# An attention and mixture kernel on eight cores: 32-column value tiles, another beginning and tail, and the first stage's transposes by DMA

## The chip, the cores and the metric

One Trainium2 chip, all 8 cores, no communication between them. The metric is the device time in microseconds of the slowest core; a run's time is that of one execution. 2048 rows of queries belong to each core (batch c // 4, rows from (c % 4) * 2048), and every core computes the keys and values of its whole batch, 8192 rows, for itself.

## The reference, cut to what matters

```python
xn = layernorm(x)                                   # x [2, 8192, 1024]
h  = layernorm(xn) * ln_scale + ln_bias
c_q, c_kv = h @ w_down_q.T, h @ w_down_kv.T          # 1024 -> 512
q, k, v = rope(c_q @ w_up_q.T), rope(c_kv @ w_up_k.T), c_kv @ w_up_v.T   # 16 heads of 64
attn = softmax(q @ k.T / 8) @ v                      # per head, all 8192 keys
s = attn @ w_out.T + xn
u = xn @ base_w.T + base_b + 2 * lora(xn, softmax(xn @ router.T))
out = x + s * silu(u)
```

## The kernel before

The program is written as one list of steps, `ORDER` (put together in lines 105 to 335), and each engine walks through the list and does its own part of every step. So the order of the list is the order of work in every queue: SP issues the loads, GpSimd (POOL) the stores and the casting weight loads, PE the matmuls, DVE and ACT the elementwise work.

**First stage, `_phase1` (line 173).** For each of 64 tiles of 128 rows: SP loads x (f32, 512 KB) into a ring of 12 (`xload`, line 1111); DVE takes statistics (`bn`, two of 128x512, line 780) and aggregates them for four tiles (`agg`, 788); ACT computes the reciprocal root (`rsq`, Ln and Exp, 1030 and 1033), DVE the shift (`nm`, 795); ACT writes the normalized tile in bf16 into a ring of four (`xh`, 1048); PE transposes it in eight blocks of 128x128 into a bank (`xt`, 564), and DVE copies the bank to xhT, the transposed chunk of 512 rows, two of them in turn (819). With the scaled weights (`wscale`: w_dkv on DVE, 807, w_dq on ACT, 1039) PE projects chunk i - 2 (`ckv` for all 16 chunks, `cq` for the first four; four groups of eight matmuls, 578), and ACT evicts with the bias (1060, 1066). That bias comes from `beta`: w.T @ ln_bias, 32 f32 matmuls of one column for each weight (552). The up-projections of the first head pair for chunk i - 3 follow in the same loop (`kp`, `qp`, `v`, `rot`, `qrot`; lines 598 to 628, on DVE 830 to 862). The first four transposed chunks are also stored for later (`xst`, 1211), and all projected chunks are (`ckvst`, 1219).

The loads start with four x tiles, then w_dkv, four more x tiles, w_dq.

**Attention, `_steps` (line 235).** 8 groups of two heads, 4 query chunks of 512 in each, 64 key blocks of 128: 2048 steps i, a block of 64 steps being one query chunk. Step i on ACT is one exponential over 128x1024 scores of two heads (1082). On PE it is followed by the scores of step i + 2 (`qk`: two matmuls, each with 64 of the 128 rows as contraction, 643 and 645, into one of two double banks). At odd steps comes `av` for two key blocks: four value matmuls of 64 columns, two heads side by side in bank 4 (665), then four matmuls with ones of 32 columns, which sum the denominators in four quarters of bank 5 (674). At even steps but two, PE takes two parts of other work: the builds of the next group's keys, values and queries and, over the first seven groups, the gate network (`lm`, `gmt`, `u`). In the last group there is none of this left, but three matmuls of the output projection (`po`, 739) instead, for chunks whose attention is done.

At the end of a block DVE copies bank 4 and bank 5 (878, 879), PE sums and spreads the denominators (`bc`, f32, 683), DVE copies them and takes the reciprocal in four pieces (884, 890) and multiplies (905). The result goes to HBM (attn_h), in the last group straight into the tile that the output projection reads.

**Tail.** After the last block: the same chain, then the output projection of the last 512 rows, 4 x 2 groups of eight matmuls, each followed by a product with the gate and a sum on DVE (1005, 1009), and a store of 512 KB for every 128 rows from GpSimd (1278). The gate tiles are loaded two ahead (`gein`, 1188).

The exponential of step i waits for its scores, and from i = 6 on also for the accumulation of step i - 6, whose buffer it takes over (lines 1079 to 1081). Lines of the steps: `_phase1` 173 to 232, `_steps` 235 to 314, `_po_parts` 317 to 330, `tensor_program` 533, `vector_program` 756, `scalar_program` 1013, `sync_program` 1098, `gpsimd_program` 1192.

Of the kernel before, what the change touches and what calls it, by code (L numbers as in the profile page):

```python
# [172 lines left out]
def _phase1():  # L173
# [4 lines left out]
    for w in range(2):  # L178
        _use(("beta", w), f"b{w}")
    for t in range(12):  # L180
        yield ("xload", t)
        if t == 3:
            yield ("wload", 1)
        if t == 7:
            yield ("wload", 0)
            yield ("trig", 0)
    for t in range(4):
        yield ("bn", t)
    for st in (("agg", 0), ("rsq", 0), ("nm", 0), ("xh", 0), ("xh", 1)):
        yield st  # L190
# [3 lines left out]
    yield ("beta", 1)  # L194
    yield ("wscale", 1)
    for i in range(1, 19):
        job = _build_job(0, i - 3) if i >= 3 else []
        for j in range(4):
# [15 lines left out]
            if i == 1 and j == 1:  # L214
                yield ("wscale", 0)
                yield ("beta", 0)
# [18 lines left out]
def _steps():  # L235
# [12 lines left out]
    for i in range(NT):  # L248
# [51 lines left out]
        for st in later.pop(i, ()):  # L300
            if st[0] == "po_ready":
# [8 lines left out]
    for p in range(4):  # L310
        yield ("rcp", e, p)
    yield ("aomul", e)
    for part in _po_parts(NCH - 1):
        yield from part


def _po_parts(n):
    out = []
    for j in range(4):
# [3 lines left out]
        if tt + 2 < 16:  # L323
            out[-1].append(("gein", tt + 2))
    if n + 2 < NCH:
        out[-1].append(("atin", n + 2))
# [11 lines left out]
def build_nc():  # L338
# [44 lines left out]
    ones = T("ones", [128, 32], BF16)  # L383
    probs = T("probs", [128, R * 1024], BF16)
# [11 lines left out]
    v0 = T("v0", [128, S], BF16)  # L396
    ffn_loraB = T("ffn_loraB", [64, D], BF16)
# [16 lines left out]
    def xnh(t):  # L414
        o = 24576 + 1024 * (t % 4)
        return arb[:, o:o + 1024]
# [40 lines left out]
    def ge_in(tt):  # L457
        return k0[:, :].bitcast(F32)[:, 2048 * (tt % 2):
                                     2048 * (tt % 2 + 1)]

    def at_buf(n):
        return v0[:, 4096 * (n % 2):4096 * (n % 2 + 1)]
# [4 lines left out]
    def v_res(g):  # L467
        return v1 if g % 2 else v0[:, :]

# [13 lines left out]
    names = (["ph0", "ph1", "wb0", "wb1", "a_ws", "v_bn", "v_agg", "v_nm", "v_ws", "v_c",  # L483
# [839 lines left out]
```

## Time and profile before

| | us |
|---|---|
| three timed runs | 2472.78, 2474.11, 2696.71 |
| median | 2474.11 |
| the profiled execution: its time | 2473.74 |
| the profiled execution: span of its slowest core | 2472.2 |
| spans of the eight cores | 2462.9 to 2472.2 |
| PE, ACT, DVE busy in the slowest core | 2324.7, 2134.5, 1005.1 |

The profile is of the slowest core (core 5). In its rows a start is in us from the span's start, L665 is line 665 of the kernel before, PEld is the weight load of a matmul, "128*64" is the part of the array that a matmul uses (rows of contraction * columns), and the bracket says how long the engine had been idle and what released it. The length of a matmul row runs to the modelled end of its last matmul, so the next group can start before it.

### The profile page before, as it was taken

How to read it: one execution, taken by the hardware profiler on the slowest of the kernel's cores; microseconds unless marked ns; L12 is line 12 of the kernel's file. 1: busy time of each engine (PE TensorE's matmuls, PEld its weight loads, DVE VectorE, ACT ScalarE, POOL GpSimd, SP SyncE). 2: the span in 40 equal slices, each digit the busy share in tenths (PEclk: the TensorE clock that was granted, in tenths of full speed). 3: DMA queues.
4: the chain of work that ended last, by engine and by line, in shares of the span. 5: the costliest groups of instructions: out<-in, count | busy, mean ns of one | idle time of the engine just before them, and what ended most of it. 6: DMA issues, size and time to landing. Idle time of an engine off the chain costs nothing.

```text
span 2472.2 us, 48919 instructions; the slowest of 8 cores (2462.9 to 2472.2 us)
## 1 busy us (share of the span) xinstructions
PE 2324.7 (94%) x17168; PEld 794.9 (32%) x17168; DVE 1005.1 (41%) x1680; ACT 2134.5 (86%) x2299; POOL 98.1 (4%) x164
## 2 busy tenths in 40 slices
PE   5988799999999999999999999999999999989996
PEld 5444333323333323232333233332333233322222
DVE  3578424434344434433343435343434444312223
ACT  2556499999999999898999999999999999999992
POOL 0000100000000000000000000000000000000000
PEclk9999899999999999999999999999999999999997
DMA  8567551222221312222231212221222122232333
GB/s 248 162 190 230 133 110 59 80 67 57 62 71 54 95 46 84 71 54 67 67 97 61 58 50 84 73 64 41 80 63 71 54 67 78 41 93 88 108 95 116
DMA packets 131370, 215.80 MB, mean 87 GB/s; under 512 B 23008, under 2 KB 88032, under 8 KB 129088
## 3 DMA queue, kind: packets, MB, share of 16 engines
q1 hardware_dynamic: 101856, 163.12, 22.1%
q0 software_dynamic: 29280, 49.56, 7.3%
q8 instruction: 147, 2.41, 0.4%
q14 instruction: 87, 0.71, 0.1%
HBM read 178.73 MB, written 41.42 MB: 89 GB/s over the span
## 4 chain that ended last, share of the span: by engine, by line
PE 64%; ACT 20%; issue 7%; DVE 5%; DMA 2%; ACTq 1%; SPq 0%; DVEq 0%; POOL 0%; POOLq 0%
ACT probs L1082 20%; PE ps L643 18%; PE ps L665 16%; PE ps L674 9%; PE ps L624 5%; PE ps L598 4%; PE ps L578 4%; PE ps L739 2%; DVE st_bn L780 2%; PE ps L683 1%; PE ps L715 1%; PE ps L552 1%; PE ps L616 1%; DMA k<-w_dkv_t 1%; PE ps L564 1%
## 5 line engine op out<-in xcount | busy, mean ns | idle before, releaser
L1082 ACT ACTIVATE probs<-ps 128x1024 bf16<-128x1024 f32 x2048 | 1977.0, 1025 | 144.9 <-PE ps L645 68.7
L643 PE MATMUL ps<-qt_d,arena 64*128 64x512 bf16 x1024 | 394.3, 385 | 33.7 <-ACT probs L1082 32.7
L643 PE MATMUL ps<-qt_d,k 64*128 64x512 bf16 x1024 | 395.3, 386 | 18.2 <-ACT probs L1082 16.9
L674 PE MATMUL ps<-probs,ones 128*32 128x512 bf16 x4096 | 410.0, 390 | 0.0
L645 PE MATMUL ps<-qt_d,k 64*128 64x512 bf16 x1024 | 396.5, 388 | 0.0
L645 PE MATMUL ps<-qt_d,arena 64*128 64x512 bf16 x1024 | 396.3, 387 | 0.0
L665 PE MATMUL ps<-probs,arena 128*64 128x512 bf16 x2048 | 319.1, 391 | 0.6 <-ACT probs L1082 0.6
L665 PE MATMUL ps<-probs,v 128*64 128x512 bf16 x2048 | 319.5, 392 | 0.0
L830 DVE TENSOR_TENSOR ab_buf<-ps,trig_r 128x512 bf16<-128x512 f32 x160 | 110.3, 690 | 392.1 <-PE ps L598 292.6
L674 PEld LDWEIGHTS ps<-probs,ones 128*32 128x32 bf16 x4096 | 105.1, 93 | 422.9 <-issue 422.9
L643 PEld LDWEIGHTS ps<-qt_d,arena 64*128 64x128 bf16 x1024 | 94.7, 92 | 308.8 <-issue 298.2
L643 PEld LDWEIGHTS ps<-qt_d,k 64*128 64x128 bf16 x1024 | 94.7, 93 | 285.5 <-issue 271.0
L624 PE MATMUL ps<-wu_d,ckv_in 128*128 128x128 bf16 x2048 | 158.8, 221 | 16.1 <-DVE qt_d L851 16.1
L598 PE MATMUL ps<-ckv_in,wu_d 128*128 128x512 bf16 x512 | 154.8, 384 | 18.6 <-DVE k L851 16.2
L578 PE MATMUL ps<-arena 128*128 128x512 bf16 x640 | 153.5, 388 | 2.1 <-DVE arena L819 2.1
L624 PEld LDWEIGHTS ps<-wu_d,ckv_in 128*128 128x128 bf16 x2048 | 117.7, 98 | 75.5 <-issue 69.1
L950 DVE SCALAR_TENSOR_TENSOR arena<-ps,st_d,ffn_bias 128x512 f32<-128x512 f32 x32 | 24.0, 751 | 233.6 <-PE ps L724 233.6
L890 DVE RECIPROCAL rec_sb<-rec_sb 128x128 f32<-128x128 f32 x128 | 113.0, 921 | 2.6
L966 DVE RECIPROCAL arena<-arena 128x128 f32<-128x128 f32 x128 | 111.2, 917 | 2.6
L665 PEld LDWEIGHTS ps<-probs,v 128*64 128x64 bf16 x2048 | 72.1, 108 | 120.1 <-issue 120.1
L665 PEld LDWEIGHTS ps<-probs,arena 128*64 128x64 bf16 x2048 | 72.1, 108 | 119.2 <-issue 119.2
L832 DVE TENSOR_TENSOR ab_buf<-ps,trig_r 128x512 bf16<-128x512 f32 x160 | 108.8, 680 | 0.0
(96 smaller groups left out, 1673.2 us busy)
## 6 DMA issues: line engine op xcount, KB each, us to landing
ckv_in<-ckv_h SPq DMA_DIRECT2D x112, 512.0 KB, 3.8
arena<-xb SPq DMA_DIRECT2D x80, 512.0 KB, 8.2
trig_r<-trig SPq DMA_DIRECT2D x128, 256.0 KB, 3.0
ge_h<-arena POOLq DMA_DIRECT2D x64, 256.0 KB, 3.9
k<-ge_h SPq DMA_DIRECT2D x16, 1024.0 KB, 6.5
ckv_h<-ckv_in POOLq DMA_DIRECT2D x16, 512.0 KB, 7.8
out<-arena POOLq DMA_DIRECT2D x16, 512.0 KB, 7.1
xnt_h<-arena POOLq DMA_DIRECT2D x4, 1024.0 KB, 8.1
```

The costliest lines, as they stand in the source:

```text
L578: i = pe.matmul(psum(st), w(k)[:, 128 * m:128 * (m + 1)], xhT(cc)[:, 512 * k:512 * (k + 1)], start=(k == 0), stop=(k == 7))
L598: i = pe.matmul(psum(key), wu(g, 0, p), ckv_chunk(g, ch)[:, 512 * p:512 * (p + 1)], start=(p == 0), stop=(p == 3))
L624: i = pe.matmul(psum(key)[:, 128 * j:128 * (j + 1)], ckv_chunk(g, ch)[:, 512 * k + 128 * j: 512 * k + 128 * (j + 1)], wu(g, 1, k), start=( ...
L643: pe.matmul(bank(2 * s), k_res(g)[0:64, 128 * k:128 * (k + 1)], qt(g, 0, 64, c), start=True, stop=True)
L645: pe.matmul(bank(2 * s + 1), k_res(g)[64:128, 128 * k:128 * (k + 1)], qt(g, 64, 128, c), start=True, stop=True).then_inc(SEM[f"s_full{s}"], 1)
L665: pe.matmul(bank(4)[64 * h:64 * (h + 1), :], v_res(g)[:, 128 * (k + t) + 64 * h: 128 * (k + t) + 64 * (h + 1)], prob(2 * j + t, h), start= ...
L674: i = pe.matmul(bank(5)[q:q + 32, :], ones[:, :], prob(2 * j + t, h), start=(k == 0), stop=(k == NK - 2))
L830: v.tensor_tensor(ab(q, 0), psum(key), trig(g, ch, 0), ALU.mult)
L832: v.tensor_tensor(ab(q, 1), psum(key), trig(g, ch, 1), ALU.mult).then_inc(emptied(key)[0], 1)
L890: link(v.reciprocal(rec_sb[:, o], rec_sb[:, o]))
L966: link(v.reciprocal(ffn_r[:, o], ffn_r[:, o]))
L1082: a.activation(probs[:, 1024 * (i % R):1024 * (i % R + 1)], score(i), AF.Exp, scale=0.125).then_inc(SEM[f"s_empty{s}"], 1)
```

## The change

1. `av`: the value matmuls use 32 columns, four for each key block instead of two.
2. First stage: no transposes on PE and no copies on DVE. SP issues a transposing DMA from the normalized tile to xhT (256 KB each, 64 of them). The ring of normalized tiles has six places, normalization runs one tile further ahead, statistics are one tile for each j.
3. Beginning: w_dkv is loaded first, w_dq after four x tiles. Both scalings are on DVE. The second shift uses a bf16 copy of w_dq that GpSimd makes and is computed behind the first projection.
4. Last group and tail: of the last 512 rows' output projection the part over the first 896 of the contraction is done in the first block of the last group (`pp`) and folded into the gate tile (e + product). Behind the last block the remaining 128 are eight matmuls into eight banks, with products and sums split between DVE and GpSimd and a store of 256 KB for each. The last reciprocal is Ln and Exp on ACT, and the last value bank isn't copied but read where it is.
5. The exponential no longer waits for the old accumulation.

```diff
@@ _phase1
+    yield ("wload", 1)
     for t in range(12):
         yield ("xload", t)
         if t == 3:
-            yield ("wload", 1)
-        if t == 7:
             yield ("wload", 0)
             yield ("trig", 0)
+    yield ("wscale", 1)
+    yield ("beta", 1)
     for t in range(4):
         yield ("bn", t)
-    for st in (("agg", 0), ("rsq", 0), ("nm", 0), ("xh", 0), ("xh", 1)):
+    for st in (("agg", 0), ("rsq", 0), ("nm", 0), ("xh", 0), ("xh", 1), ("xh", 2)):
         yield st
     for t in range(4, 8):
         yield ("bn", t)
     yield ("agg", 1)
-    yield ("beta", 1)
-    yield ("wscale", 1)
+    yield ("wscale", 0)
...
-                if t + 2 < 64:
-                    yield ("xh", t + 2)
-                _use(("xt", t), f"t{t % 2}")
+                if t + 3 < 64:
+                    yield ("xh", t + 3)
                 yield ("xt", t)
...
-            if i < 15 and j >= 2:
-                yield ("bn", 4 * i + 2 * j)
-                yield ("bn", 4 * i + 2 * j + 1)
+            if i < 15:
+                yield ("bn", 4 * i + 4 + j)
...
+                    if kind == "cq" and i == 2 and j == 0:
+                        yield ("beta", 0)
@@ _steps
         if i == 7 * 256:
             yield ("wout",)
-            yield ("atin", 0)
-            yield ("atin", 1)
-            yield ("gein", 0)
-            yield ("gein", 1)
+            for st in (("atin", 3), ("gein", 12), ("gein", 13), ("gein", 14),
+                       ("gein", 15), ("atin", 0), ("gein", 0), ("gein", 1)):
+                yield st
+            after(i + 18, ("pp_ready",))
...
-    for p in range(4):
-        yield ("rcp", e, p)
     yield ("aomul", e)
-    for part in _po_parts(NCH - 1):
-        yield from part
+    for q in range(8):
+        yield ("pf", q)
+
+def _pp_parts():
+    out = []
+    for tt in range(12, 16):
+        for h in range(2):
+            out += _parts(("pp", tt, h), f"b{h}", 7)
+    out[-1].append(("atin", 1))
+    return out
@@ tensor_program
-            elif kind == "xt":
-                t = st[1]
-                take(st)
-                pe.wait_ge(SEM["a_xh"], t + 1)
-                for k in range(8):
-                    i = pe.transpose(
-                        bank_bf(t % 2)[:, 128 * k:128 * (k + 1)],
-                        xnh(t)[:, 128 * k:128 * (k + 1)], ident[:, :])
-                give(st, i)
...
                 if m == 0:
-                    pe.wait_ge(*emptied(("xt", 4 * cc + 2)))
-                    pe.wait_ge(*emptied(("xt", 4 * cc + 3)))
+                    for j in range(4):
+                        pe.wait_ge(SEM[f"xtd{4 * (cc % 2) + j}"], 16 * (cc // 2 + 1))
...
                 for t in range(2):
-                    for h in range(2):
+                    for q in range(4):
                         pe.matmul(
-                            bank(4)[64 * h:64 * (h + 1), :],
-                            v_res(g)[:, 128 * (k + t) + 64 * h:
-                                     128 * (k + t) + 64 * (h + 1)],
-                            prob(2 * j + t, h), start=(k + t == 0),
+                            bank(4)[32 * q:32 * (q + 1), :],
+                            v_res(g)[:, 128 * (k + t) + 32 * q:
+                                     128 * (k + t) + 32 * (q + 1)],
+                            prob(2 * j + t, q // 2), start=(k + t == 0),
                             stop=(k + t == NK - 1))
...
+            elif kind == "pf":
+                q = st[1]
+                tt, h = 12 + q // 2, q % 2
...
+                pe.matmul(po_bank(q), ao_sb[:, 128 * (tt - 12):
+                                            128 * (tt - 11)],
+                          wout[:, 7168 + 512 * h:7168 + 512 * (h + 1)],
+                          start=True, stop=True).then_inc(SEM["p_pe"], 1)
@@ vector_program
-                v.tensor_copy(
-                    xhT(cc).rearrange("p (k t) -> p k t", t=512)[
-                        :, :, 128 * j:128 * (j + 1)],
-                    bank_bf(t % 2).rearrange("p (k t) -> p k t", t=128)
-                ).then_inc(emptied(st)[0], 1)
...
+            elif kind == "pf":
+                q = st[1]
...
+                v.wait_ge(SEM["p_pe"], q + 1)
+                v.tensor_tensor(pf_t(q), po_bank(q),
+                                ge[:, 512 * h:512 * (h + 1)],
+                                ALU.mult).then_inc(SEM["v_po"], 1)
+                if q % 2 == 0 or q == 7:
...
+                    v.tensor_tensor(e, pf_t(q), e,
+                                    ALU.add).then_inc(SEM["v_out"], 1)
@@ scalar_program
                 t = st[1]
                 a.wait_ge(SEM["v_nm"], t // 4 + 1)
-                if t >= 4:
-                    a.wait_ge(*full(("xt", t - 4)))
+                if t >= 6:
+                    a.wait_ge(SEM[f"xtd{(t - 6) % 8}"],
+                              16 * ((t - 6) // 8 + 1))
...
-                if i >= R:
-                    a.wait_ge(SEM["av"], (i - R) // 2 + 1)
...
+            elif kind == "bc" and st[1] == NT // NK - 1:
+                a.wait_ge(*full(st))
+                link(a.activation(rec_sb[:, :], psum(st), AF.Ln))
+                a.wait_ge(SEM["a_c"], chain[0])
+                a.activation(rec_sb[:, :], rec_sb[:, :], AF.Exp,
+                             scale=-1.0).then_inc(SEM["a_pf"], 1)
@@ sync_program
+            elif kind == "xt":
+                t = st[1]
+                cc, j = divmod(t, 4)
+                sp.wait_ge(SEM["a_xh"], t + 1)
+                if j == 0 and cc >= 2:
+                    sp.wait_ge(*full(("cq" if cc < 6 else "ckv", cc - 2, 3)))
+                    if cc < 6:
+                        sp.wait_ge(SEM[f"xst{cc % 2}"], 16 * (cc // 2))
+                sp.dma_start(
+                    out=xhT(cc).rearrange("p (k t) -> p k t", t=512)[
+                        :, :, 128 * j:128 * (j + 1)],
+                    in_=xnh(t), transpose=True).then_inc(SEM[f"xtd{t % 8}"], 16)
@@ gpsimd_program
         wu_load(0)
+        gp.wait_ge(SEM["wb0"], 16)
+        gp.tensor_copy(wbeta, wstage(0)).then_inc(SEM["g_cast"], 1)
...
+            elif kind == "pf" and st[1] in (1, 3, 5):
...
+                gp.tensor_tensor(e, pf_t(q), e,
+                                 ALU.add).then_inc(SEM["p_add"], 1)
```

## Rows read from the trace of the kernel before

**Rows 1.** The page: span, busy time of the engines, weight loads of L674

```profile
span 2472.2 us, 48919 instructions; the slowest of 8 cores (2462.9 to 2472.2 us)
...
PE 2324.7 (94%) x17168; PEld 794.9 (32%) x17168; DVE 1005.1 (41%) x1680; ACT 2134.5 (86%) x2299; POOL 98.1 (4%) x164
...
L674 PEld LDWEIGHTS ps<-probs,ones 128*32 128x32 bf16 x4096 | 105.1, 93 | 422.9 <-issue 422.9
```

**Rows 2.** Timeline of PE: the first score matmul

```profile
293.40 0.37 PE L643 MATMUL ps<-qt_d,k 64*128 64x512 bf16 x1 [1.01 <-DVE k L851]
```

**Rows 3.** Timeline from 2425 to 2473: the last accumulator copies

```profile
2428.84 0.69 DVE L878 COPY av_sb<-ps 128x512 f32<-128x512 f32 x1 [6.73 <-PE ps L674]
```

**Rows 4.** Timeline of PE from 2120 to 2132, attention steps with builds

```profile
2121.07 0.62 PE L665 MATMUL ps<-probs,v 128*64 128x512 bf16 x4
...
2121.62 0.40 PE L674 MATMUL ps<-probs,ones 128*32 128x512 bf16 x4
...
2121.96 0.39 PE L643 MATMUL ps<-qt_d,k 64*128 64x512 bf16 x1
...
2122.28 0.62 PE L624 MATMUL ps<-wu_d,ckv_in 128*128 128x128 bf16 x8
...
2122.83 0.39 PE L643 MATMUL ps<-qt_d,k 64*128 64x512 bf16 x1
```

**Rows 5.** The chain that ended last, first stage (start, length, what)

```profile
25.01 13.78 PE ps L552 x64
38.79 1.73 PE ps L564 x16
...
59.07 5.77 PE ps L578 x16
...
192.64 2.39 DVE st_bn L780 x4
...
205.18 2.39 DVE st_bn L780 x4
...
197.99 1.73 PE ps L578 x8
```

**Rows 6.** Blocks: length, busy PE, PEld, DVE, ACT, POOL, clock, DMA share, GB/s

```profile
370.13:2157.07 1786.94, 1746.77 (x13256) 550.03 (x13254) 730.92 (x1172) 1679.37 (x1791) 60.37 (x105) 1.00 0.22 66
2157.07:2219.82 62.75, 52.31 (x388) 15.19 (x388) 12.19 (x17) 61.14 (x65) 1.61 (x3) 1.00 0.42 107
2219.82:2428.84 209.02, 199.22 (x1346) 56.72 (x1344) 51.40 (x72) 189.97 (x191) 6.40 (x12) 1.00 0.32 100
```

**Rows 7.** Timeline from 2170 to 2180 and of ACT there, no builds

```profile
2174.16 0.37 PE L643 MATMUL ps<-qt_d,arena 64*128 64x512 bf16 x1 [0.41 <-ACT probs L1082]
...
2175.37 0.39 PE L643 MATMUL ps<-qt_d,arena 64*128 64x512 bf16 x1
...
2173.91 1.94 ACT L1082 ACTIVATE probs<-ps 128x1024 bf16<-128x1024 f32 x2
...
2175.92 1.02 ACT L1082 ACTIVATE probs<-ps 128x1024 bf16<-128x1024 f32 x1
```

**Rows 8.** Groups by line, whole span: the copy of the transposes, the gate's exponential

```profile
L819 DVE COPY arena<-ps 128x1024 bf16<-128x1024 bf16 x64 | 43.7, 683 | 35.2 <-PE ps L564 35.2
...
L1095 ACT ACTIVATE arena<-arena 128x512 f32<-128x512 f32 x32 | 20.3, 633 | 0.0
```

**Rows 9.** DMA issues of the whole span: size and median time to landing

```profile
ge_h<-arena POOLq DMA_DIRECT2D x64, 256.0 KB, 3.9
...
identb<-ident SPq DMA_DIRECT2D x1, 32.0 KB, 1.8
```

**Rows 10.** Stretches of the first stage (columns as in rows 6)

```profile
0.00:290.00 290.00, 238.51 (x1619) 144.37 (x1620) 174.07 (x357) 141.28 (x187) 20.11 (x31) 0.99 0.63 193
20.00:40.00 20.00, 14.99 (x78) 15.02 (x79) 6.74 (x17) 8.54 (x13) 0.00 (x0) 1.00 1.01 317
...
175.00:200.00 25.00, 21.58 (x172) 12.36 (x171) 20.34 (x42) 15.32 (x21) 1.50 (x2) 1.00 0.78 234
```

More of the change, by code:

```diff
@@ L300, in _steps @@
         for st in later.pop(i, ()):
-            if st[0] == "po_ready":
+            if st[0] == "pp_ready":
+                queue += _pp_parts()
+            elif st[0] == "po_ready":
                 queue += _po_parts(st[1])
@@ L322, in _po_parts @@
             out += _parts(("po", tt, h), f"b{h}", 8)
-        if tt + 2 < 16:
+        if tt + 2 < 12:
             out[-1].append(("gein", tt + 2))
-    if n + 2 < NCH:
-        out[-1].append(("atin", n + 2))
+    if n == 0:
+        out[-1].append(("atin", 2))
     return out
@@ L468, in v_res @@
         return v1 if g % 2 else v0[:, :]
+    wbeta = probs[:, 0:4096]
     def wstage(w):
@@ L489, in build_nc @@
              [f"xld{i}" for i in range(XR)] +
+             [f"xtd{i}" for i in range(8)] + ["outd2"] +
+             [f"gep{i}" for i in range(12, 16)] +
              [f"{n}{i}" for n in ("sb", "kin", "trg") for i in range(3)] +
@@ L1011, in vector_program @@
                                 ALU.add).then_inc(SEM["v_out"], 1)
+            elif kind == "pp" and st[3] == 6:
+                _, tt, h, _ = st
+                key = st[:3]
+                ge = ge_in(tt)
+                v.wait_ge(*full(key))
+                if h == 0:
+                    v.wait_ge(SEM[f"gep{tt}"], 16)
+                if tt == 12 and h == 0:
+                    v.wait_ge(SEM["v_ge"], 32)
+                else:
+                    v.wait_ge(SEM["pf"], 2 * (tt - 12) + h)
+                v.tensor_tensor(po_t, psum(key),
+                                ge[:, 512 * h:512 * (h + 1)],
+                                ALU.mult).then_inc(emptied(key)[0], 1)
+                v.wait_ge(*emptied(key))
+                e = ge[:, 1024 + 512 * h:1024 + 512 * (h + 1)]
+                v.tensor_tensor(e, po_t, e, ALU.add).then_inc(SEM["pf"], 1)
+            elif kind == "pf":
+                q = st[1]
+                tt, h = 12 + q // 2, q % 2
+                ge = ge_in(tt)
+                if q == 0:
+                    v.wait_ge(SEM["outd0"], 96)
+                    v.wait_ge(SEM["outd1"], 96)
+                v.wait_ge(SEM["p_pe"], q + 1)
+                v.tensor_tensor(pf_t(q), po_bank(q),
+                                ge[:, 512 * h:512 * (h + 1)],
+                                ALU.mult).then_inc(SEM["v_po"], 1)
+                if q % 2 == 0 or q == 7:
+                    v.wait_ge(SEM["v_po"], q + 1)
+                    if q == 0:
+                        v.wait_ge(SEM["pf"], 8)
+                    e = ge[:, 1024 + 512 * h:1024 + 512 * (h + 1)]
+                    v.tensor_tensor(e, pf_t(q), e,
+                                    ALU.add).then_inc(SEM["v_out"], 1)
     def scalar_program(a):
@@ L1064, in scalar_program @@
                 _, cc, m = st
+                if cc == 0 and m == 0:
+                    a.wait_ge(*emptied(("beta", 0)))
                 a.wait_ge(*full(st))
@@ L1189, in sync_program @@
                              in_=ge_h[128 * tt:128 * (tt + 1), :]
-                             ).then_inc(SEM[f"gei{tt % 2}"], 16)
+                             ).then_inc(SEM[f"gep{tt}" if tt >= 12 else
+                                            f"gei{tt % 2}"], 16)
+            elif kind == "pf":
+                q = st[1]
+                tt, h = 12 + q // 2, q % 2
+                if q % 2 == 0 or q == 7:
+                    sp.wait_ge(SEM["v_out"], 24 + (q // 2 + 1 if q < 7 else
+                                                   5))
+                else:
+                    sp.wait_ge(SEM["p_add"], q // 2 + 1)
+                sp.dma_start(out=out_d[128 * tt:128 * (tt + 1),
+                                       512 * h:512 * (h + 1)],
+                             in_=ge_in(tt)[:, 1024 + 512 * h:
+                                           1024 + 512 * (h + 1)]
+                             ).then_inc(SEM["outd2"], 16)
+        sp.wait_ge(SEM["outd2"], 128)
     def gpsimd_program(gp):
```

138 lines of the change are left out of this document (82 added, 56 removed).

## The prediction

> **What bounds the kernel now.** I read the page first, then the timeline of TensorE (PE) in the attention part, then one stretch in which ScalarE (ACT) is the limit, then stretches, lines and DMAs of the first stage, and the tail last.
>
> The page gives a span of 2472.2 us with PE at 94% and ACT at 86% [rows 1]. The execution took 2473.74 us, 1.5 us more than its span; the median of the three timed runs is 2474.11 us. All sums are against the profiled execution.
>
> Three parts follow each other: the first stage up to the first score matmul at 293.4 [rows 2], the attention steps until the last accumulation is copied from 2428.84 on, and a tail of 43.4 us to the end [rows 3].
>
> In the attention part the timeline is a chain without a hole [rows 4]. Reading start to next start: four value matmuls (128*64 tiles) 0.55 us, four denominator matmuls (128*32) 2121.62 to 2121.96, 0.34 us, two score matmuls (64*128) 0.32 us, eight small build matmuls (128*128) 0.55 us. Two or four tiles stream side by side, so the pure streaming of these is 2 x 0.217, 1 x 0.217, 1 x 0.217 and 8 x 0.056 us, where 0.217 is 1.73 us / 8 from the projection matmuls [rows 5]. Each group is longer than that by 0.10 to 0.12 us, and each is followed by one with another tile shape. So a change of shape costs about 0.115 us. A pair of steps has five groups and five such changes.
>
> Is ACT close behind? 27 blocks of 64 steps take 1786.94 us, 66.18 each, 1.034 us per exponential [rows 6]. The block of 62.75 us that follows has no builds. There [rows 7] two exponentials take 1.94 us where one takes 1.02, so ACT repeats every 0.92 us, and yet the one at 2175.92 comes late: its second score matmul began at 2175.37, behind the value and denominator groups, and the exponential followed 0.55 us later. It came 1.21 us, one score pair and both groups, behind the one at 2174.16, which had itself waited for an exponential. So even where ACT seems the limit, one gap in four exponentials is PE's 0.88 us. ACT's own floor is 64 x 0.92 = 58.9 us per block plus about 1 us for the small exponentials of the gate.
>
> **Attention: value tiles of 32 columns (lines 663 to 670).** Four 64-column matmuls per pair of steps become eight of 32 columns. Four of them run side by side as the denominators do, so they are two rounds of 0.217, as before. What goes is the change of shape between values and denominators, since both are 128*32 now: 0.55 + 0.34 becomes about 0.77 us, 0.115 less per pair. Twelve weight loads and matmuls in 0.65 us is 54 ns for each couple; the eight couples of L624 in 0.55 us run at 56 ns plus the change [rows 4], so this is just at a rate the trace shows. 28 blocks x 32 pairs x 0.115 = 103 us at most. The new length of a block would be 66.18 - 3.7 = 62.5 us, above ACT's 60, so PE stays the bound, but not by much; I take 100 us. Bounds: a gain of 108 us (0.12 instead of 0.115), and a loss of 65 us: if the 93 ns of a weight load [rows 1] were exposed once in each of two extra rounds, a pair would gain 0.19 - 0.115 = 0.075 us. In the trace the second round of L665 shows no such exposure, so I stay at the upper side.
>
> The wait of each exponential for an older accumulation (line 1081) goes too. Scores are issued behind that accumulation on PE already, and ACT repeats in 0.92 us with the wait in place: nothing.
>
> **Last group (g = 7).** Its first block is 62.75 us, the other three 209.02, 69.7 each [rows 6], with three output matmuls in every second step. The change puts 56 matmuls of the last 512 rows' projection (all but the last 128 of the contraction) into the first block, in 19 slots. Such a pair costs PE 0.32 + 0.77 + 0.32 + 0.75 (three matmuls and a shape change) = 2.16 us, 41 us for 19, and the other 13 pairs at ACT's 1.86 make 24: 65 us, +2.5. The three others have 22 such pairs each and gain 0.115 on them: about -3 each with the rest. Sum -7 us. The loads that go with it (one more attention tile, four gate tiles of 1 MB) lie in a block with DMA at 0.42 [rows 6] and delay nothing that is near.
>
> **Tail.** Before: copy of two accumulators, the broadcast matmul, a copy, four reciprocals, a product, then 64 matmuls with their products, sums and stores. After: one copy (0.61), the f32 broadcast (1.1 and 0.2 of waits), Ln and Exp on ACT (0.7 + 0.6: the gate's exponential of 128x512 takes 0.63 [rows 8], and one source is in PSUM), one product 0.7, 8 matmuls into eight banks, the first ready 0.4 us later. Then VectorE (DVE) does 8 products and 5 sums at 0.8 us start to start: 10.4 us; the three sums on GpSimd lie beside it. No row shows a GpSimd sum; between nothing and 3 x 2 us behind, I take nothing. Last sum at 2428.84 + 0.6 + 1.3 + 1.5 + 0.8 + 0.4 + 10.4 = 2443.8, and 256 KB land in 3.9 us [rows 9] after 0.4 of issue: 2448. So -24 us, between -16 and -27.
>
> **Beginning.** Before, the shift matmuls of the second weight start at 25.01 when it lands, take 13.78 us in f32, the other shift as long again, and the first projection starts at 59.07 [rows 5]. After, that weight is the first load: 2 MB at 317 GB/s [rows 10] is 6.6 us, landing near 12.5. Its shift runs 12.5 to 26.3. DVE scales the weight meanwhile but then waits for that shift (it is ahead of the statistics in its order), so the first statistics run 26.4 to 31.4 (8 x 0.63), then aggregate, Ln and Exp with the table load of 1.3, the small product: 34.2; three normalizations of 1.18: 37.8, the next Ln and Exp, the fourth: 39.5; its transposition by DMA lands about 4.5 us later: 44. That is -15 us. The second shift is in bf16 now (32 matmuls of one column, at most 0.108 each, 3.5 us) and behind the first projection, waiting for a cast on GpSimd (no row; 4 to 12 us from about 27 on, so it is there by then; what GpSimd has queued behind it, the store of the first transposed chunk, has over 15 us of room). SP's order: the transposition waits for its normalization, and the next x load, which needs the same, is behind it; the wait for the old xhT buffer could hold the x loads, but twelve of them are ahead.
>
> **First stage.** 16 transposes on PE take 1.73 us [rows 5], so each chunk of 512 rows loses 3.46 us on PE, and 4 copies of 0.68 [rows 8] on DVE. In the four first chunks PE is the bound (they also carry the query projection), -13.8 us. Later chunks come every 12.54 us (192.64 to 205.18 [rows 5]), with PE at 21.6 of 25 us, DVE at 20.3, ACT at 15.3 and DMA at 0.78 [rows 10]. Without transposes PE would allow 9.1 us, DVE and ACT 7.7. What is late next is DMA. 232 GB/s x 12.54 us = 2.9 MB per chunk, 9.2 us at the 317 GB/s of the saturated stretch 20 to 40 [rows 10]. Four transpositions of 256 KB at the same price are 0.83 us each, 3.3 together: 12.5 us per chunk, just no gain. No transposing DMA is in the trace. Bounds of one: 0.83 us (as plain bytes), and 14.4 us: the plain load of ident, 32 KB in 128 rows of 256 B, lands in 1.8 us [rows 9], eight times one behind another. The nearest row is plain bytes between large tiles, since transfers are pipelined through 16 engines; with some loss for small pieces I take 1.0 us: nine chunks with x loads behind them at 13.2 (+6), the last three, which load no x, at 9.5 (-9). Sum of the stage: -13.8 + 6 - 9 = -17; the first score matmul comes at 293.4 - 15 - 17 = 261. A check from the totals: 193 GB/s x 290 us = 56 MB [rows 10] is 177 us at 317 GB/s; with 64 us of transpositions, 4 of start and 20 behind the last tile, 265. I take -30 for beginning and stage together.
>
> The Trainium skill has two rules here that disagree. "VectorE: DVE Perf Modes", section "The three transpose paths", gives 1309 ns for one 128x128 block by DMA; eight per tile and 64 tiles would be an estimate of 670 us, by which this change would be much slower (rival a). "Advanced Engine Details and Errata", section "X-Bar Transpose (TRN2)", says that transposing DMAs are as fast as regular ones, which is my sum. No row here decides.
>
> **Sum.** -30 (beginning and stage) - 100 (value tiles) - 7 (last group) - 24 (tail) = -161: 2473.7 - 161 = 2313, which I round to 2315 us.
>
> **Rivals.**
> (a) The transposition by DMA is dear: one stream, its price p in series. First score matmul at 177 + 64p + 24 + 5 = 206 + 64p. The other three parts give back 131 us, so the kernel is even with before at 206 + 64p = 424, p = 3.4 us, and over 2% slower from p = 4.2. At p = 6 it is 590, total 2640; at the far end, 14.4, some 3180. By the 1309 ns of the Trainium skill's "VectorE: DVE Perf Modes", p would be an estimate of 10.5. For it: small blocks land slowly one by one [rows 9], and SP issues all of them in order with its x loads. Against: plain DMAs of 256 KB land in 3.9 us [rows 9], several in flight, and 317 GB/s come of it. Slower: 0.13. A middle price (2 to 3.4 us, time 2385 to 2474): 0.10.
> (b) Weight loads of eight small tiles are not hidden: the 100 us turn into a loss of up to 65: 2313 + 165 = 2478, no change. Against it, L665's two rounds and L624's 56 ns. 0.06.
> (c) ACT becomes the bound in the blocks: block at 64 instead of 62.5, the value tiles give 60 us: 2355. For it: in the quiet block ACT's busy time is 61.14 of 62.75 [rows 6]. Against: its gaps are PE's. 0.14.
>
> **How the numbers follow.** Forecast 0.57 (2270 to 2370), (c) 0.14, (a) middle 0.10, (a) slower 0.13, (b) 0.06. Range 2265 to 2440: it takes in (c) and the lower half of the middle prices; (b) and dear transpositions are left out. Faster by over 2% (under 2425; 2% is about what a measurement of this kernel can tell from no change): 0.57 + 0.14 + 0.07 = 0.78. Within 2%: 0.09. Slower: 0.13.
>
> **What would show it.** Value group to denominators 0.44 and denominators to scores 0.33 in the timeline; blocks near 62.5; exponentials at 0.92 or 0.97 on average; first projection near 44, first score matmul near 261, DMA share near 1 from 100 to 230; one transposition landing in 5 us or less while others are in flight; end 20 us behind the last accumulation. Wrong if value rounds are over 0.25 us, or SP's queue is solid with transposing issues and chunks come in over 15 us.

## The result, and the profile after

The changed kernel takes 2487.95 us (median), the kernel before 2474.3 us beside it: a ratio of 1.0052, with a 95% interval of 1.0036 to 1.0068. It is not 6% faster, as forecast; it is half a per cent slower. The profiled execution took 2485.89 us. Some executions of these programs run longer on part of the cores, at a lower clock; the ratios here leave them out, so they can differ from those of the plain medians.

Read from each trace (us; blocks are 64 steps; "last copy" is the copy of the last accumulator):

| | first projection | first score matmul | 27 blocks with builds | first block of the last group | last copy | span |
|---|---|---|---|---|---|---|
| before | 59.07 | 293.40 | 1786.9 | 62.8 | 2428.84 | 2472.2 |
| forecast | 44 | 261 | 62.5 each | 65 | | |
| after | 54.23 | 412.81 | 1704.0 | 75.4 | 2463.93 | 2484.3 |

The first stage takes 119.4 us more. Attention, from the first score matmul to the last copy, takes 2051.1 us instead of 2135.4 (-84.3), and the tail 20.4 instead of 43.4 (-23.0). Together that is +12.1, the difference of the spans. Attention and tail paid most of what was forecast, and the first stage took it all back. The page says so in its slices already (of the row of digits, each slice is 62.1 us), and two instants put numbers to it; they answer to [rows 1 to 3]:

```profile
span 2484.3 us, 53613 instructions; the slowest of 8 cores (2463.8 to 2484.3 us)
...
PE 2140.1 (86%) x20436; PEld 742.3 (30%) x20720; DVE 976.7 (39%) x1632; ACT 2116.2 (85%) x2293; POOL 103.6 (4%) x164
...
PE   3755456999999999999999989999999999979996
...
PEclk9886778999999999999999999999999999999998
...
DMA  9665767322212231223123221222122122161332
```

```profile
412.81 0.37 PE L665 MATMUL ps<-qt_d,k 64*128 64x512 bf16 x1 [1.01 <-DVE k L882]
```

```profile
2463.93 0.69 DVE L911 COPY den_sb<-ps 128x512 f32<-128x512 f32 x1 [6.71 <-PE ps L696]
```

In slices 2 to 6, 62 to 373 us, nothing is full: PE at 4 to 7 tenths, its clock at 6 to 8, DMA at 5 to 7. That points to a chain of waits, and neither to the matmuls nor to the bandwidth. SyncE (SP) shows it, from 200 to 240 us (start, length, instruction):

```profile
200.79 0.33 SPq L1213 DMA_DIRECT2D trig_r<-trig  x1
201.28 1.24 SPq L1192 DMA_TRANSPOSE arena<-arena  x1
202.61 0.53 SPq L1181 DMA_DIRECT2D arena<-xb  x1
203.23 1.52 SPq L1192 DMA_TRANSPOSE arena<-arena  x1
...
209.31 1.88 SPq L1192 DMA_TRANSPOSE arena<-arena  x1
211.28 0.54 SPq L1181 DMA_DIRECT2D arena<-xb  x1
224.94 0.33 SPq L1213 DMA_DIRECT2D trig_r<-trig  x1
225.42 1.25 SPq L1192 DMA_TRANSPOSE arena<-xnh_more  x1
```

SP starts four transpositions within 8.5 us and then issues nothing from 211.8 to 224.9, for 13 us, though the next tiles are there (ACT normalizes three tiles ahead). The instruction that ends the gap is the load of the next rope table, `trig`. The waits of SP up to 420 us name what it waited for (total, times, longest):

```profile
SPq L1210 <- DVE ab_buf L863: 192.6, 16, 20.2
...
SPq L1187 <- ACT arena L1113: 10.5, 1, 10.5
```

L1210 is the wait for DVE's product with the table that this load overwrites (ring of three: the keys of chunk i - 3). Before, the same wait stood in the same place, over 0 to 300 us:

```profile
SPq L1128 <- DVE ab_buf L832: 184.1, 16, 24.3
```

There it held up x loads only, and twelve of them were ahead. Now the four transpositions of chunk i - 1 stand behind it. The chain of work that ended last closes the circle. This is one chunk of it (L600 is the projection, L620 the keys, L861 and L863 DVE's products, L1213 the table load):

```profile
209.31 7.46 DMA arena<-arena
216.77 0.14 issue
216.91 3.57 PE ps L600 x8
220.48 0.76 PE ps L620 x2
221.24 1.73 PE ps L600 x8
222.97 0.45 PE ps L620 x2
...
223.58 0.10 DVE ab_buf L861
...
224.18 0.69 DVE ab_buf L863
224.94 0.33 SPq L1213
```

The last transposition of a chunk lands, PE projects that chunk and forms the keys of the one before it behind its first matmuls, DVE multiplies them by the table, and only then does SP issue the next transpositions. From one table load to the next it is 8.52 us of issues, 7.46 of flight, 0.14, 7.98 on PE and DVE, 0.05, in all 24.15. These parts stand one behind another; only the rest of the projection and the builds run beside the next issues. And PE, which had been idle for 13 us, starts again at the lower granted clock:

```profile
216.91 3.57 PE L600 MATMUL ps<-arena 128*128 128x512 bf16 x8 [13.09 <-DMA arena<-arena]
...
221.08 1.89 PE L600 MATMUL ps<-arena 128*128 128x512 bf16 x8
```

The granted clock is 0.50 (1.2 GHz) over the first eight matmuls, which take 3.57 us, and 1.00 (2.4 GHz) over the eight that take 1.89. From 200 to 250 us it is 0.73 in the mean (stretch and length; busy PE, PEld, DVE, ACT, POOL; clock, DMA share, GB/s):

```profile
200.00:250.00 50.00, 25.39 (x123) 11.59 (x125) 18.95 (x40) 16.95 (x22) 1.51 (x2) 0.73 0.59 158
486.51:2190.49 1703.98, 1606.68 (x16486) 539.71 (x16708) 730.05 (x1174) 1663.97 (x1790) 60.49 (x105) 0.99 0.23 69
2190.49:2265.93 75.44, 61.53 (x565) 18.33 (x572) 23.26 (x34) 63.51 (x66) 1.62 (x3) 0.93 0.51 156
2265.93:2463.93 198.00, 183.30 (x1704) 55.27 (x1726) 50.82 (x73) 188.55 (x190) 6.42 (x12) 1.00 0.29 91
```

The last three answer to [rows 6]: 63.1 us per block with builds (66.18 before), 75.4 for the first block of the last group (62.75), 66.0 for the others (69.7). Two of the forecast's steps stand in PE's timeline, against [rows 4]: values to denominators 0.44 us, denominators to scores 0.32.

```profile
599.74 0.61 PE L687 MATMUL ps<-probs,v 128*32 128x512 bf16 x8
600.18 0.39 PE L696 MATMUL ps<-probs,ones 128*32 128x512 bf16 x4
600.50 0.39 PE L665 MATMUL ps<-qt_d,k 64*128 64x512 bf16 x1
```

### The profile page after: what moved, and what is told of

Its sections match the earlier page's. It is cut to its first block, busy times and chain, and to the rows that moved or that the text cites. A ratio compares the mean times of both kernels' runs of the same rounds, so it can differ in the third digit from the quotient of the medians.

```text
span 2484.3 us, 53613 instructions; the slowest of 8 cores (2463.8 to 2484.3 us)
## 1 busy us (share of the span) xinstructions
PE 2140.1 (86%) x20436; PEld 742.3 (30%) x20720; DVE 976.7 (39%) x1632; ACT 2116.2 (85%) x2293; POOL 103.6 (4%) x164
## 2 busy tenths in 40 slices
DMA packets 199541, 232.89 MB, mean 94 GB/s; under 512 B 90656, under 2 KB 155680, under 8 KB 197248
## 4 chain that ended last, share of the span: by engine, by line
ACT 61%; PE 14%; issue 11%; DMA 5%; SPq 5%; DVE 3%; ACTq 0%; POOL 0%; DVEq 0%; another core or an unknown queue 0%; POOLq 0%
ACT probs L1146 61%; PE ps L600 4%; SPq L1192 3%; PE ps L665 2%; DMA arena<-arena 2%; PE ps L687 2%; PE ps L705 1%; DMA arena<-xnh_more 1%; SPq L1181 1%; PE ps L620 1%; PE ps L696 1%; DVE rec_sb L922 1%; DVE ab_buf L863 1%; PE ps L583 1%; DMA wu_d<-w_uq_t 1%
## 5 line engine op out<-in xcount | busy, mean ns | idle before, releaser
L696 PE MATMUL ps<-probs,ones 128*32 128x512 bf16 x4096 | 400.8, 381 | 0.0
L687 PE MATMUL ps<-probs,v 128*32 128x512 bf16 x4096 | 317.4, 387 | 0.0
L687 PE MATMUL ps<-probs,arena 128*32 128x512 bf16 x4096 | 316.5, 386 | 0.7 <-ACT probs L1146 0.7
L600 PE MATMUL ps<-arena 128*128 128x512 bf16 x620 | 174.2, 434 | 161.9 <-DMA arena<-arena 111.4
L861 DVE TENSOR_TENSOR ab_buf<-ps,trig_r 128x512 bf16<-128x512 f32 x160 | 110.3, 690 | 494.9 <-PE ps L620 365.4
L1124 ACT ACTIVATE ckv_in<-ps,vecs 128x512 bf16<-128x512 f32 x64 | 43.7, 683 | 140.9 <-PE ps L600 140.9
L620 PE MATMUL ps<-ckv_in,wu_d 128*128 128x512 bf16 x463 | 147.2, 392 | 15.4 <-issue 5.7
L696 PEld LDWEIGHTS ps<-probs,ones 128*32 128x32 bf16 x4096 | 110.5, 97 | 112.4 <-issue 2.1
L600 PEld LDWEIGHTS ps<-arena 128*128 128x128 bf16 x640 | 67.6, 108 | 254.7 <-issue 203.0
L863 DVE TENSOR_TENSOR ab_buf<-ps,trig_r 128x512 bf16<-128x512 f32 x160 | 108.9, 681 | 0.0
```

The lines of the kernel that those rows point to most:

```text
L600: i = pe.matmul(psum(st), w(k)[:, 128 * m:128 * (m + 1)], xhT(cc)[:, 512 * k:512 * (k + 1)], start=(k == 0), stop=(k == 7))
L620: i = pe.matmul(psum(key), wu(g, 0, p), ckv_chunk(g, ch)[:, 512 * p:512 * (p + 1)], start=(p == 0), stop=(p == 3))
L687: pe.matmul(bank(4)[32 * q:32 * (q + 1), :], v_res(g)[:, 128 * (k + t) + 32 * q: 128 * (k + t) + 32 * (q + 1)], prob(2 * j + t, q // 2), s ...
L696: i = pe.matmul(bank(5)[q:q + 32, :], ones[:, :], prob(2 * j + t, h), start=(k == 0), stop=(k == NK - 2))
L861: v.tensor_tensor(ab(q, 0), psum(key), trig(g, ch, 0), ALU.mult)
L863: v.tensor_tensor(ab(q, 1), psum(key), trig(g, ch, 1), ALU.mult).then_inc(emptied(key)[0], 1)
```

## The experiments

Theory A: the order of SP's queue. The table load's wait stands ahead of the transpositions and makes the chunks serial. Theory B: the transposing DMAs are themselves this slow (rival (a), with a price near 3.2 us by 206 + 64p = 412.8).

**e1, the table load behind the transpositions** (the changed kernel, one step moved):

```diff
             if i < 16 and j == 0:
-                yield ("trig", i)
                 yield ("rsq", i)
...
+            if i < 16 and j == 3:
+                yield ("trig", i)
```

> The changed kernel, but SP loads the rope table of iteration i behind that iteration's four transpositions instead of ahead of them. Theory A (SP's order: the table load waits for a product of the same iteration's keys, and the transpositions stand behind it, so transposing and projecting alternate): chunks come every 14 to 16 us instead of 24, the first score matmul near 300 instead of 413, total near 2375. Theory B (the transposing DMAs themselves are too dear for SP's queue or the 16 engines): chunks stay at 22 us or more, first score matmul over 380, total over 2450.

Measured: 2360.52 us, ratio 0.951 (0.9425 to 0.9595); first score matmul at 288.52 instead of 412.81. Nothing but the place of one 256 KB load in each chunk has changed, so theory A holds for 124 us. The wait has shrunk to 21 us in all by 300 us, and from 198 to 231 us SP's queue has no gap. Below it stands the stretch from 200 to 250, with the columns as above:

```profile
SPq L1212 <- DVE ab_buf L865: 21.0, 6, 6.0
```

```profile
200.00:250.00 50.00, 37.81 (x175) 16.77 (x176) 25.81 (x55) 25.38 (x33) 2.35 (x4) 0.83 1.16 272
```

DMA went from a share of 0.59 and 158 GB/s to 1.16 and 272 (the share adds up the time of packets, and here comes to more than the time of 16 engines). From one table load to the next (211.84 to 226.89) a chunk takes 15.05 us.

**e9, the order untouched, a ring of four tables** (the changed kernel; the wait in the same place is now for the keys of one chunk before, which are done):

```diff
-        o = 1024 * ((16 * g + ch) % 3) + 512 * half
+        o = 1024 * ((16 * g + ch) % 4) + 512 * half
...
-                if n >= 3:
-                    pg, pc = divmod(n - 3, 16)
+                if n >= 4:
+                    pg, pc = divmod(n - 4, 16)
                     sp.wait_ge(*emptied(("kp", pg, pc)))
```

> The changed kernel with the order of its steps untouched, but four places for the rope table instead of three, so that the table load of iteration i waits for a product of iteration i - 1, which is done, and no longer for one of its own iteration. Theory A (that wait, standing ahead of the transpositions in SP's queue, makes the loss): the same gain as from moving the load in e1: first score matmul at 285 to 295, total 2355 to 2370. Rival (in e1 it was the changed place of the load among the DMAs): first score matmul stays over 380.

Measured: 2370.32 us, 0.9554 (0.9513 to 0.9595), first score matmul at 292.53. This is nearly the same gain by another way: it is this wait, and not what else e1's order may have moved.

```profile
200.00:250.00 50.00, 41.10 (x191) 18.36 (x190) 28.19 (x62) 28.58 (x38) 3.01 (x4) 0.79 1.17 292
```

**e4, the kernel before with the transpositions by DMA alone** (`xt` moved from PE and DVE to SP as in the change, `trig` still ahead of it):

```diff
-                if t + 2 < 64:
-                    yield ("xh", t + 2)
+                if t + 3 < 64:
+                    yield ("xh", t + 3)
...
+                sp.dma_start(
...
+                    in_=xnh(t), transpose=True).then_inc(SEM[f"xtd{t % 8}"], 16)
```

> The kernel before with the transposing DMAs alone (six normalized tiles, one tile further ahead, table load ahead of them as in the changed kernel). Both theories: the first score matmul moves from 293 to 405 to 420, blocks stay at 66.2, total near 2474 + 120 = 2594. If the beginning or the statistics' order of the changed kernel made the loss, under 2530.

Measured: 2595.95 us, 1.0459 (1.0383 to 1.0535); the first score matmul at 412.79. This part alone makes the whole loss. That the changed kernel's 412.81 is met to 0.02 us is chance, since the first projection is at 58.81 here and at 54.23 there.

**e2, the changed kernel with the transposes back on PE and DVE** (all the rest of the change kept):

```diff
+            elif kind == "xt":
...
+                    i = pe.transpose(
+                        bank_bf(t % 2)[:, 128 * k:128 * (k + 1)],
+                        xnh(t)[:, 128 * k:128 * (k + 1)], ident[:, :])
```

> The changed kernel with the first stage's transposes back on PE and their copies on DVE; beginning, value tiles and tail stay. Both theories: the whole loss is in the first stage, so it goes: chunks at 12.5 us as before, first score matmul at 285 to 293, attention blocks at 62.5 as after, total 2355 to 2370. If other parts of the change (order of the statistics, both scalings on DVE) had their share in the loss, first score matmul over 310.

Measured: 2347.66 us, 0.9462 (0.9392 to 0.9533); first score matmul at 273.39, 15 us ahead of e1 and 12 ahead of the earliest expected. The seven chunks behind the first five come every 11.03 us, where they took 12.55 before and 13.89 in e1 (counted from ACT's first eviction of one chunk's projection to that of the next). So the rest of the change sped up the first stage too. The kernel before had the statistics of two tiles in a row on its critical chain, 2.39 us [rows 5], and the changed one has one tile for each j; but no run separates this from the longer ring. And even with the wait out of the way, transposing by DMA loses to PE here:

```profile
200.00:250.00 50.00, 49.53 (x395) 28.85 (x394) 42.71 (x88) 35.26 (x45) 3.76 (x5) 1.00 0.61 207
```

PE is full at the full clock with DMA at 0.61. e1 has PE at 37.81 of 50, clock 0.83, and a DMA share of 1.16.

**e6, every transposition issued twice** (e1; the second goes into a part of `probs` that nothing reads then, and waits for the one two tiles before, a wait that does not show among SP's longest):

```diff
+                sp.dma_start(
+                    out=probs[:, 4096 + 1024 * (t % 2):5120 + 1024 * (t % 2)
+                              ].rearrange("p (k t) -> p k t", t=128),
+                    in_=xnh(t), transpose=True).then_inc(SEM[f"dup{t % 2}"], 16)
```

> e1 (table load behind the transpositions), with each of the 64 transpositions issued a second time into a buffer that nobody reads: 64 more of the same price p. Theory A2 (in e1 what is left is the price of the transpositions in SP's queue and the 16 engines): the first score matmul moves from 288.5 by 64p, with p between 1.25 (shortest issue) and 2.2 us (mean issue), 370 to 430, total 2440 to 2500. Rival (e1 is bound by the two chunk buffers and their latency): less than 30 us.

Measured: 2469.95 us, 0.9975 (0.9964 to 0.9986); first score matmul at 398.16, +109.6 us over e1, as theory A2 had it: 1.71 us for each of 64 additional transpositions in place. Each holds SP for 1.2 us at least, 2.2 in the mean. SP is full with them, but so are the 16 DMA engines by their share (1.13), so this doesn't say which of the two sets the price:

```profile
213.69 1.22 SPq L1198 DMA_TRANSPOSE arena<-xnh_more  x1
215.00 2.54 SPq L1204 DMA_TRANSPOSE probs<-xnh_more  x1
```

**e7, the x loads from ScalarE's queue** (e1, for the tiles from 12 on, so that SP issues only transpositions and tables):

```diff
+            elif kind == "xload" and st[1] >= XR:
+                t = st[1]
+                a.wait_ge(SEM["a_xh"], t - XR + 1)
+                a.wait_ge(SEM["v_bn"], t - XR + 1)
+                a.dma_start(out=x_ring(t),
...
```

> e1, with the x loads behind the first twelve issued by ACT instead of SP. If SP's sequencer time is the bound (four transpositions of 1.2 to 4.3 us and four loads of 0.54 in each chunk of 14.6 us): chunks at 12.5 us or less, first score matmul at 255 to 270, total near 2335. If the 16 DMA engines are (their share is 1.16 there): first score matmul within 8 us of 288.5 and total within 8 us of 2360.

Measured: 2435.45 us, 0.9838 (0.9809 to 0.9866), first score matmul at 371.53. Both expectations missed: the first score matmul comes 83 us later than in e1. Issuing the transpositions holds SP for 3.6 us each in the mean and 18.3 at most, where e1 has 2.3 and 6.5. SP stands in the issue itself and not at a wait. Below it is the stretch from 200 to 250 us:

```profile
190.17 0.53 SPq L1222 DMA_DIRECT2D trig_r<-trig  x1
190.85 17.06 SPq L1201 DMA_TRANSPOSE arena<-xnh_more  x2
```

```profile
200.00:250.00 50.00, 27.78 (x129) 12.57 (x132) 16.55 (x36) 18.51 (x24) 1.50 (x2) 0.73 1.15 209
```

The DMA engines are as occupied as in e1 (1.15 against 1.16) and move 209 instead of 272 GB/s. The Trainium skill says in "DMA: Bandwidth & Descriptors", section "Issuing engines are not separate DMA queues", that DMAs started by several engines end on the same 16 engines and only sequencer time is saved. That fits with there being no gain; why the transpositions lose so much beside loads from a second queue was not tried further and stays open.

**e3, the kernel before with 32-column value tiles alone:**

```diff
-                    for h in range(2):
+                    for q in range(4):
                         pe.matmul(
-                            bank(4)[64 * h:64 * (h + 1), :],
+                            bank(4)[32 * q:32 * (q + 1), :],
```

> The kernel before with 32-column value tiles alone; the exponential keeps its wait. If the change of tile shape is the whole gain: blocks 62.5 instead of 66.2, last group's later blocks 66.3, total 2474 - 95 = 2380. If the removed wait had a share in it: blocks at 64 or more, total over 2400.

Measured: 2383.28 us, 0.9603 (0.9533 to 0.9673). 27 blocks take 1710.8 us instead of 1786.9, 2.8 less each, the last three 66.4 instead of 69.7: the span is 90.6 us shorter. With 63.4 us a block lies between the two expectations (62.5, and 64 or more if the exponential's wait has a share); e10 settles that share.

**e5, the last group's projection later** (e2 with the two lines below): the projection starts ten steps later, when its loads are there.

```diff
-            after(i + 18, ("pp_ready",))
+            after(i + 28, ("pp_ready",))
```

> e2 (transposes on PE), with the early part of the last rows' projection ten steps later in the last group's first block. In the changed kernel that block takes 75.4 us and PE stands 8.1 us in it for the attention tile's load, which waits for a result of the block before. Theory: the stall goes, block at 65 to 67, total 2347.7 - 9 = 2338. Rival (the loads of gate tiles and weights slow the block, wherever the matmuls stand): block still over 72, total unchanged.

What it mends stands in the changed kernel's timeline from 2210 to 2222, where the first output matmul of the group waits 8.12 us for a tile whose load was issued from 2210.88 on, the scores are queued behind it, and ScalarE (ACT) has nothing for 8.69 us:

```profile
2210.88 0.38 SPq L1259 DMA_DIRECT2D v<-attn_h  x1
...
2217.76 1.06 PE L777 MATMUL ps<-arena,v 128*128 128x512 bf16 x2 [8.12 <-DMA v<-attn_h]
...
2219.46 1.02 ACT L1146 ACTIVATE probs<-ps 128x1024 bf16<-128x1024 f32 x1 [8.69 <-PE ps L667]
```

Measured: ratio 0.9447 (0.942 to 0.9475), from 2334.81 and 2340.46 us; the plain median of all four is 2371.26. The block shrank from 75.5 to 65.5 us, as the edit should do. The span fell by 4.4 us only, since the very first block, which the edit does not touch, took 76.6 us here and 72.4 in e2; in e8, which has this edit too, the last copy comes 9.3 us ahead of e2's.

**e8, the copy of the first shift behind the statistics** (e5, one step moved), to see what holds the first projection:

```diff
     yield ("wscale", 1)
-    yield ("beta", 1)
...
     yield ("agg", 1)
+    yield ("beta", 1)
```

> e5, and DVE takes the result of the first shift (beta of w_dkv) behind the statistics of the first eight tiles instead of ahead of them. Theory: DVE stood 10.7 us for that shift in the beginning and everything follows DVE: first projection at 42 to 45 instead of 52, total 7 to 9 us under e5. Rival (the x tiles land too late for it, since the weight goes first): under 3 us.

Measured: 2336.37 us, 0.9439 (0.9417 to 0.946); first projection at 51.7 instead of 53.98, first score matmul at 272.97 instead of 274.53. The rival was right: the wait for PE's shift is gone, and DVE waits for x tiles instead. A gain isn't shown at all: the same program in e11 has the two instants at 52.21 and 274.83, and e2, with the copy where it was, has 51.96 and 273.39.

```profile
35.45 1.29 DVE L829 BATCH_NORM_STATS2 st_bn<-arena 128x6 f32<-128x512 f32 x2 [6.76 <-DMA arena<-xb]
```

**e10, the exponential's wait put back** (e8, `if i >= R: a.wait_ge(SEM["av"], (i - R) // 2 + 1)` ahead of each), beside **e11, e8 once more**:

> e8, with the exponential's wait for the accumulation of six steps before put back. e3, which has it, needed 1710.8 us for its first 27 blocks where e2, without it, needed 1703.6. If the wait is the reason: 27 blocks in 1710 to 1712 us, total 6 to 9 us over e8. If it is something else: within 2 us of e8.

> e8 unchanged, beside e10 on the same chip: 2332 to 2336 us, 27 blocks in 1703.6 us.

Measured: 2343.28 us, 0.946 (0.9428 to 0.9493), and 2336.54 us, 0.9421 (0.9388 to 0.9455). The intervals of the ratios overlap, but 27 blocks take 1709.9 us with the wait and 1703.2 and 1703.6 without; e3, which has it too, takes 1710.8. Without the wait the seven other traces with 32-column tiles and this change lie between 1702.3 and 1704.0. So it costs 6 to 7 us, about 4 ns for each of 1728 exponentials.

e8 is the best of all: 5.6 and 5.8% less than before in its two tests, by the change without its transpositions by DMA and the projection ten steps later; the moved copy adds nothing that can be told from chance.

## Why the prediction was wrong

Forecast 2315 us, faster; measured 2487.95, no change to speak of, outside the range. By its steps:

- **The step that failed: SP's order.** The prediction said "the transposition waits for its normalization, and the next x load, which needs the same, is behind it; the wait for the old xhT buffer could hold the x loads, but twelve of them are ahead". It listed what stands behind the transposition and left out what stands ahead of it: `("trig", i)`, the first step of every iteration, with a wait of 184 us in total in the trace of before, over the very stretch that was read. That wait was harmless because its queue carried only loads with a lead of twelve. Each chunk goes once around the wait and its circle, in 23.2 us in the mean of seven (12.55 before). Taking the wait out of the way gives back 124 us (e1). It is not rival (a) in its mechanism, though 412.8 reads like its middle price (206 + 64 x 3.2).
- **The price of a transposition, the term p.** Taken at 1.0 us. Additional ones cost 1.71 in place (e6). The bounds, 0.83 and 14.4, hold it, and it is nearer the lower. With p = 1.0 the later chunks were forecast at 13.2 us, and seven of them take 13.89 in e1; the last three 9.4 against 9.5. The 1309 ns per 128x128 block of the Trainium skill's "VectorE: DVE Perf Modes" ("The three transpose paths") makes an estimate of 10.5 us, six times what e6 measured. The Trainium skill's "Advanced Engine Details and Errata" ("X-Bar Transpose (TRN2)") has transposing DMAs as fast as regular ones; with the 317 GB/s of [rows 10] that is an estimate of 0.83, half of what e6 measured. That DMA would be late next fits e1, with a share of 1.16 (SP's queue is full there too), and is wrong for the changed kernel, with 0.59.
- **That PE's relief would pay in the four first chunks: -13.8 forecast, -0.3 in e1.** With the wait gone the first score matmul comes at 288.5 (e1), not 261, and this is half of those 27 us; 10 more come from the beginning. From the first eviction of the first chunk to that of the fifth it takes 79.5 us before, 80.6 in e2 and 79.2 in e1. At its best a chunk takes 19.0 us in e1 and 20.8 in e2: 1.8 less, and not 3.46. The first takes 19.9 instead of 16.5, since PE waits 3.9 us for a transposition and goes on at a granted clock of 0.58. PE transposes reach the first score matmul at 273.4, 15 us sooner than e1, and so the rest of the change shortens the stage by 20 us (293.4 to 273.4) without a transposing DMA.
- **Beginning: -15 forecast, -4.8 measured.** The weight landed at 15.95, not 12.5; its shift was copied at 29.85 instead of 26.3, and the four transpositions went out from 38.98 to 50 with x loads between them, not one behind another. The bf16 shift of 3.5 us measures 0.94. Without DVE's wait nothing more comes back that is clear of chance (e8, e11), for the x tiles are late next.
- **Value tiles: right in kind, somewhat large.** Value group 0.44 us and 0.32 to the scores, as forecast to 0.01. e3 gives -90.6 for the tiles alone, where -109 stood in the sum (100, and 3 in each of the last three blocks). PE saves 0.13 us per pair, 4.2 per block, and the block 2.8. The prediction had PE stay the bound, and that step was wrong as well. The pages of before, e3 and after give these shares of the span to the chain that ended last:

```profile
PE 64%; ACT 20%; issue 7%; DVE 5%; DMA 2%; ACTq 1%; SPq 0%; DVEq 0%; POOL 0%; POOLq 0%
ACT 45%; PE 35%; issue 11%; DVE 5%; DMA 2%; ACTq 1%; SPq 0%; DVEq 0%; POOL 0%; POOLq 0%
ACT 61%; PE 14%; issue 11%; DMA 5%; SPq 5%; DVE 3%; ACTq 0%; POOL 0%; DVEq 0%; another core or an unknown queue 0%; POOLq 0%
```

In the 27 blocks ACT's exponentials have 22.9% of the chain before, 48.0% in e3 and 73.4% after (with the exponential's wait put back it is 49.3% in e10, against 67.7% in e8). In after ACT is busy for 1664 of the 1704 us, 61.6 per block, where the forecast had put its floor at 60. So rival (c) was right in its mechanism and small in its price: 63.1 us per block, four tenths of the way from 62.5 to its 64. Rival (b), exposed weight loads, did not happen.
- **The exponential's wait: "nothing".** It is worth 6 to 7 us (e10). The argument that PE orders it anyway took the wait to cost time only where it stalls. The instruction stands in ACT's own order, and ACT had become the bound; that this is why it costs 4 ns each is my reading, no run shows it.
- **Last group: -7 forecast.** The first block took 12.7 us more, not 2.5, since its projection stood 10 steps too early for its loads. I had only asked whether the loads would delay others, not whether they would be there; with e5's placing it is 65.5, against 65 forecast. The other three gave 3.7 each (3 forecast).
- **Tail: -24 forecast, -23.0 measured,** but with errors that cancel. Three of the five sums on DVE were slower (below), but products followed one another at 0.6 us instead of 0.8, so both together took 10.6 us against 10.4. The stores landed in 2.0 to 2.1 us instead of 3.9, but the program ended 2.5 us behind the last landing, at 2481.79, and the forecast had nothing there.

## What to carry to other kernels

When a step is moved to an in-order queue, list every wait ahead of it in that queue, with its total from the profile's waits: one that cost nothing when loads with a long lead were behind it becomes the pace of the loop as soon as a short-lead step stands there. Then follow the circle, from the wait to what it needs and back, and add up one turn; here that was 24.15 us, where a chunk took 12.54 before [rows 5]. A wait that can be moved behind the steps, or be made one chunk older by one more buffer, is worth trying before the moved operation itself is blamed; and work that depends on fresh loads inside a full pipeline should be placed by when they land, not by when they are issued.

## What was not expected of the hardware

- A sum of two SBUF operands on DVE takes 0.69 us alone and 1.25 to 1.26 beside GpSimd's own sum (1.26 to 1.27); products with one operand in PSUM stay at 0.67 to 0.69. In the tail after (L1082 and L1383 are sums of 128x512):

```profile
2469.98 0.69 DVE L1082 TENSOR_TENSOR cq_keep<-arena,cq_keep 128x512 f32<-128x512 f32 x1 [0.17 <-DVE arena L1074]
...
2471.43 1.26 POOL L1383 TENSOR_TENSOR cq_keep<-arena,cq_keep 128x512 f32<-128x512 f32 x1 [13.12 <-DVE arena L1074]
2471.98 1.26 DVE L1082 TENSOR_TENSOR cq_keep<-arena,cq_keep 128x512 f32<-128x512 f32 x1
```

- Issuing a transposing DMA holds SP for 1.24 us at least, 3.9 at most in the changed kernel, where a plain one of 512 KB takes 0.54; it lands in a median of 5.7 us (the view of DMA issues, the 44 from the first four places of the ring):

```profile
arena<-arena SPq DMA_TRANSPOSE x44, 5.7
```

- With the x loads on another queue, issuing one of them held SP for up to 18.3 us (e7), with the DMA share as it was.
- They are cut small: the page counts 90656 packets under 512 B, and 23008 before. That is 1057 for each of the 64 transpositions of 256 KB, and the 64 additional ones of e6 bring 1056 each (158240 in all).
